# Perceiver block: a smaller first score product, query weights loaded once, layer norms applied behind the projections, and the last two chunks interleaved

## The edit

- Prologue: 4 in place of 8 pairs of warm-up matmuls. Of wq, which lies three times in device memory, one copy is loaded. The keys of chunk 0 are computed in an order that begins with what is ready first, and the transposes for the queries stand between them; ScalarE evicts them. The maximum is taken over 32 keys, with a stack of its own that has only the high part of keys and queries. wv is split by GpSimd (scaling, low part) and ScalarE (high part) in place of VectorE. x and the identity are loaded from ScalarE's queue.
- VectorE centres the rows of x + bo, b2, Wo and W2 during chunks 3 to 8 and puts each mean in a 257th column.
- Last chunks: scores 0 and 1 of chunk 48 stand between the weighted values of chunk 47, and scores 2 and 3 behind them.
- The sum check goes behind the division; its two flags are written while the output projection is made.
- Layer norms 1 and 2: TensorE turns x1 and x2, which are centred already, and the deviation is applied later: by bias rows times the deviation, the mask times 1/deviation, and a factor at the values and at x2.
- Fewer steps to the slots; the transposes of `disp` go into the first expert product. `pe_idle` counts change from 6, 10, 8, 3, 4 to 3, 1, 1, 1, 1, 1, 3, 3, 1.

```diff
...
-        WARM = 8
+        WARM = 4
...
-                sp.dma_start(c_sb[:, 0:EARLY], consts[:, 0:EARLY]).then_inc(pro("consts"), 16)
-            load(sp, s, c, 1)
+                wq_once = wq.rearrange("p e (j s r) -> p e j s r", j=NPAIR, s=NSLOT)[:, :, :, 0, :]
+                for e in range(KT):
+                    sp.dma_start(wq_sb[:, e, :, :], wq_once[:, e, :, :]).then_inc(pro("wq"), 16)
             if first:
                 sp.dma_start(wv_f, wv).then_inc(pro("wv"), 16)
+            load(sp, s, c, 1)
             load(sp, s, c, 2)
             if first:
-                sp.wait_ge(pro("kst_ones_a"), 2)
+                sp.wait_ge(pro("kst_set"), 1)
+                sp.wait_ge(pro("k_first"), 1)
+                sp.dma_start(kst_first[0::STEP, :, :], k_first[:, :, :]).then_inc(pro("kst_first"), 16)
+                sp.wait_ge(pro("kst_set"), 4)
             stack_high(sp, s, c, 0)
+            stack_low(sp, s, c, 0)
             load(sp, s, c, 3)
             stack_high(sp, s, c, 1)
             stack_low(sp, s, c, 1)
...
+                pool_rstd(pool, pro)
             pool_ctx_lo(pool, s, c, 0)
             if first:
-                pool_rstd(pool, pro)
+                pool.wait_ge(pro("wv"), 16)
+                nc.gpsimd.tensor_scalar(wv_f, wv_f, GROWN, None, ALU.mult).then_inc(pro("wv_grown"), 1)
             pool_ctx_lo(pool, s, c, 1)
+            if first:
+                pool.wait_ge(pro("wv_hi"), 1)
+                nc.gpsimd.tensor_tensor(wv_lo[:, :, :], wv_f, wv_hi[:, :, :], ALU.subtract).then_inc(pro("wv_lo"), 1)
             pool_ctx_lo(pool, s, c, 2)
             def body(c):
@@ -475,26 +491,55 @@
                                               start=True, stop=True)
                 mm.then_inc(s("heads_scores"), 1)
...
+        def pe_first_keys(pe):
+
+            def product(m, w, src, e, stop=False):
+                return nc.tensor.matmul(k_ps3[:, m, :], w[:, e, m * P:(m + 1) * P], src[0][:, e, :], start=False,
+                                        stop=stop, skip_group_check=True)
+
+            nc.tensor.matmul(k_ps[:, :], zeros[:, 0:P], zeros[:, :], start=True, stop=False, skip_group_check=True)
+            pe.wait_ge(fast("ctx_hi"), 1)
+            for m in range(KT):
+                pe.wait_ge(pro("wk_hi"), m + 1)
+                for e in range(KT):
+                    product(m, wk_hi, ctx_hi, e)
+                pe.wait_ge(pro("wk_lo"), m + 1)
+                for e in range(KT):
+                    product(m, wk_lo, ctx_hi, e)
+                if m == 0:
+                    pe.wait_ge(pro("consts"), 16)
+                    pe_turn(pe, pro, xn, pro("xn"))
+            pe.wait_ge(fast("ctx_lo"), 1)
+            for m in range(KT):
+                for e in range(KT):
+                    mm = product(m, wk_hi, ctx_lo, e, stop=(e == KT - 1))
+            mm.then_inc(fast("keys"), 1)
...
         def pe_queries(pe):
-            pe.wait_ge(pro("consts"), 16)
-            pe_turn(pe, pro, xn, pro("xn"))
-            pe_clear([0, 1])
             pe.wait_ge(pro("xn_t"), 1)
-            pe.wait_ge(pro("wq"), 16)
+            pe.wait_ge(pro("wq"), 16 * KT)
             for e in range(KT):
-                w = wq_sb[:, e, :].rearrange("p (j s r) -> p j s r", j=NPAIR, s=NSLOT)[:, :, 0, :]
-                mm = nc.tensor.matmul(q_ps, xn_t[:, e, :], w, start=(e == 0), stop=(e == KT - 1))
+                mm = nc.tensor.matmul(q_ps, xn_t[:, e, :], wq_sb[:, e, :, :], start=(e == 0), stop=(e == KT - 1))
             mm.then_inc(pro("q_ps"), 1)
+
+        def pe_first_max(pe):
+
+            for p in range(NPAIR):
+                for a in range(2):
+                    rows = slice(TILE * a, TILE * a + TILE)
+                    mm = nc.tensor.matmul(s_ps[0][:, a * 512 + p * FIRST:a * 512 + (p + 1) * FIRST],
+                                          q_st[rows, p, :], kst_first[rows, p, :], start=True, stop=True)
+            mm.then_inc(fast("heads_scores"), 1)
         def pe_clear(halves):
...
-            if first:
+                pe_first_keys(pe)
                 pe_queries(pe)
-            for m in range(KT):
-                pe_keys(pe, s, c, 1, m)
-            if first:
-                pe.wait_ge(pro("q_rep"), 2)
-                pe_turn_queries(pe, pro)
+                pe.wait_ge(pro("q_first"), 1)
+                pe_turn_queries(pe, pro, q_first, q_tp_first)
+                pe_keys(pe, s, c, 1, 0)
                 pe.wait_ge(pro("q_st_a"), 1)
                 pe.wait_ge(pro("q_st_b"), 1)
-                pe.wait_ge(s("stack0"), 16 * NDMA)
-                pe_max(pe, s, 0, MAXK)
+                pe.wait_ge(pro("kst_first"), 16)
+                pe_first_max(pe)
+                pe_keys(pe, s, c, 1, 1)
                 pe.wait_ge(pro("wv_lo"), 1)
-            for t in range(KEYT):
-                pe_values(pe, s, c, 0, t)
+                pe_values(pe, s, c, 0, 0)
+                pe.wait_ge(pro("q_rep"), 2)
+            else:
+                for k in range(2):
+                    for m in range(KT):
+                        pe_keys(pe, s, c, k, m)
+                pe_values(pe, s, c, 0, 0)
             pe.wait_ge(s("row_max"), 1)
...
             def body(c):
-                for i in (0, 1):
-                    pe_scores(pe, s, c, i)
+                final = c.it is None and c.u == NCH - 1
+                if not final:
+                    for i in (0, 1):
+                        pe_scores(pe, s, c, i)
                 if c.has(AHEAD):
                     for m in range(KT):
                         pe_keys(pe, s, c, AHEAD, m)
                 if c.has(1):
                     for t in range(KEYT):
                         pe_values(pe, s, c, 1, t)
-                for i in (2, 3):
-                    pe_scores(pe, s, c, i)
+                if not final:
+                    for i in (2, 3):
+                        pe_scores(pe, s, c, i)
                 if c.has(-1):
                     for i in (2, 3):
                         pe_weighted(pe, s, Chunk(c.u - 1, c.it), i)
+                if final:
+                    for i in (2, 3):
+                        pe_scores(pe, s, c, i)
                 for i in (0, 1):
+                    if c.it is None and c.u == NCH - 2:
+                        pe_scores(pe, s, Chunk(NCH - 1), i)
...
-            act_ctx_hi(act, s, c, 0)
             if first:
-
-                act.wait_ge(pro("wk"), 16)
+                act.dma_start(x_sb[:, :], x).then_inc(pro("x"), 16)
+                act.dma_start(c_sb[:, 0:EARLY], consts[:, 0:EARLY]).then_inc(pro("consts"), 16)
                 for m in range(KT):
+                    act.wait_ge(pro("wk"), 16)
                     nc.scalar.activation(by_slot(wk_hi, m), by_pair(wk_f, m), ACT.Copy, scale=GROWN)\
                       .then_inc(pro("wk_hi"), 1)
-            act_keys(act, s, c, 0)
-            act_ctx_hi(act, s, c, 1)
-            stack_low(act, s, c, 0)
-            if first:
-                act.wait_ge(pro("q_ps"), 1)
-                nc.scalar.activation(q_rep[:, :, :, 0], q_ps, ACT.Copy).then_inc(pro("q_hi"), 1)
-                act.wait_ge(pro("q_hi"), 1)
-                nc.scalar.activation(q_rep[:, :, :, 2], q_rep[:, :, :, 0], ACT.Copy).then_inc(pro("q_rep"), 1)
-            act_ctx_hi(act, s, c, 2)
-            act_keys(act, s, c, 1)
-            if first:
-                act_queries(act, pro)
+                    if m == 0:
+                        act_ctx_hi(act, s, c, 0)
+                act.wait_ge(pro("xn_t_ps"), 1)
+                nc.scalar.activation(xn_t[:, :, :], s_ps[0][:, 0:D].rearrange("p (e q) -> p e q", e=KT), ACT.Copy,
+                                     scale=SCALE).then_inc(pro("xn_t"), 1)
+                act_ctx_hi(act, s, c, 1)
+                act.wait_ge(s("keys"), 1)
+                nc.scalar.activation(k_first[:, :, :], k_ps3[:, :, 0:FIRST], ACT.Copy, scale=1.0 / GROWN)\
+                  .then_inc(pro("k_first"), 1)
+                act_keys(act, s, c, 0)
+                act.wait_ge(pro("wv_grown"), 1)
+                nc.scalar.activation(wv_hi[:, :, :], wv_f, ACT.Copy).then_inc(pro("wv_hi"), 1)
+                act_queries(act, pro, q_tp_first)
...
+                                     ACT.Copy).then_inc(pro("q_rep"), 1)
+                act_keys(act, s, c, 1)
+                act_ctx_hi(act, s, c, 2)
+            else:
...
-                for b in range(2):
-                    nc.vector.memset(kst[b][:, :, :].bitcast(F32), ONES_FP16).then_inc(pro("kst_ones_a"), 1)
+                nc.vector.memset(kst_first[:, :, :].rearrange("p j k -> p (j k)").bitcast(F32), 0.0).then_inc(pro("kst_set"), 1)
+                for b in range(3):
+                    nc.vector.memset(kst[b][:, :, :].bitcast(F32), ONES_FP16).then_inc(pro("kst_set"), 1)
                 dve.wait_ge(pro("x"), 16)
                 dve_moments(dve, pro, x_sb)
-                dve_key_weights(dve)
+                dve.wait_ge(pro("consts"), 16)
```

(200 more changed lines are left out.)

164 lines of the change are left out of this document (82 added, 82 removed).

## The computation

```python
x   = in x[0]                      # [128, 256];  ctx: [12544, 256], 16 heads of 16
q   = layernorm(x) @ Wq.T; k = ctx @ Wk.T; v = ctx @ Wv.T
x   = x + softmax(0.25 * q k^T per head) v @ Wo.T + bo
n   = layernorm(x)                                  # (x - mean) / sqrt(var + 1e-5)
k, q, v = split(n @ W1 + b1)
x   = x + (tril(q k^T) v per head) @ W2 + b2        # masked, no softmax
n   = layernorm(x)
g   = softmax(n @ wg); e = argmax(g)                # at most 16 rows for each expert
x   = x + g[e] * relu(n @ w1[e]) @ w2[e]            # 0 for rows beyond an expert's 16
```

## Baseline

| what | us |
|---|---|
| median of 3 runs (lowest, highest) | 346.46 (346.03, 347.64) |
| the profiled execution: its time; its span | 345.69; 343.6 |
| busy in the span: PE, ACT, DVE, POOL | 329.0, 249.2, 90.5, 63.2 |
| first scores of chunk 0 start | 17.25 |
| last weighted values end | 295.43 |
| flags of the check written; sums divided | 297.37; 298.00 |
| output projection ends; x1 ready | 301.13; 301.66 |
| x2 ready | 315.46 |
| slots (disp) ready; first expert product starts | 320.45; 322.24 |
| result written by VectorE | 340.37 |

### Its profile

One profiled execution on the slowest core, in us unless ns is written; L12 is line 12 of the kernel. 1 busy time (PEld: TensorE's weight loads), 2 busy tenths in 40 slices (PEclk: granted clock), 3 DMA queues, 4 the chain that ended last, 5 costly groups with the idle time before them and its releaser, 6 DMA issues.

```text
span 343.6 us, 14563 instructions
## 1 busy us (share of the span) xinstructions
PE 329.0 (96%) x6287; PEld 262.1 (76%) x6287; DVE 90.5 (26%) x165; ACT 249.2 (73%) x313; POOL 63.2 (18%) x72
## 2 busy tenths in 40 slices
PE   8699999999999999999999999999999998798895
PEld 4478888888888888888888888888888886555352
DVE  5722121213121313121212121212222221344421
ACT  3498888888889897988888888888888888200120
POOL 6212121212121212121222212121212110010000
PEclk9999999999999999999999999999999999989999
DMA  7449534337463363553633735437333411199200
GB/s 260 137 126 275 158 97 138 112 116 245 121 236 116 114 237 120 168 184 108 243 108 122 229 123 178 175 105 247 104 124 110 125 49 50 22 418 423 122 2 17
DMA packets 32721, 52.93 MB, mean 154 GB/s; under 512 B 3888, under 2 KB 23600, under 8 KB 30640
## 3 DMA queue, kind: packets, MB, share of 16 engines
q1 hardware_dynamic: 32544, 52.33, 45.3%
q10 hardware_dynamic: 144, 0.13, 0.1%
HBM read 33.05 MB, written 0.13 MB: 97 GB/s over the span
## 4 chain that ended last, share of the span: by engine, by line
PE 93%; DVE 3%; ACT 2%; issue 1%; POOL 0%; DVEq 0%; ACTq 0%; POOLq 0%
PE o_ps L459 26%; PE k_ps L407 20%; PE v_ps L423 18%; PE s_ps L444 16%; PE s_ps L1126 2%; PE o_ps L780 2%; PE o_ps L502 2%; ACT weights_f L582 1%; PE k_ps L1145 1%; PE v_ps L1145 1%; PE k_ps L735 1%; PE s_ps L1072 1%; PE s_ps L1171 0%; PE v_ps L1057 0%; DVE chunk_max L636 0%
## 5 line engine op out<-in xcount | busy, mean ns | idle before, releaser
L582 ACT ACTIVATE weights_f<-s_ps 128x1024 f32<-128x1024 f32 x196 | 189.7, 1021 | 40.1 <-PE s_ps L444 40.0
L374 POOL TENSOR_TENSOR ctx_lo<-ctx_f,ctx_hi 128x512 f16<-128x512 f32 x49 | 56.7, 1158 | 216.3 <-ACT ctx_hi L558 216.3
L459 PE MATMUL o_ps<-weights_f,v_st 128*17 128x128 f32 x3136 | 95.1, 273 | 0.0
L619 DVE SCALAR_TENSOR_TENSOR k_lo<-k_ps,k_hi 128x512 f16<-128x512 f32 x49 | 33.9, 692 | 206.3 <-ACT k_hi L564 206.3
L459 PEld LDWEIGHTS o_ps<-weights_f,v_st 128*17 128x17 f32 x3136 | 81.4, 98 | 5.1
L444 PE MATMUL s_ps<-q_st,kst 64*128 64x128 f16 x1568 | 61.4, 217 | 2.3 <-ACT weights_f L582 1.8
L444 PEld LDWEIGHTS s_ps<-q_st,kst 64*128 64x128 f16 x1568 | 44.0, 94 | 23.4 <-issue 17.4
L407 PE MATMUL k_ps<-ctx_hi,wk_hi 128*128 128x256 f16 x196 | 37.9, 275 | 0.0
L423 PE MATMUL v_ps<-wv_hi,ctx_hi 128*128 128x256 f16 x196 | 37.4, 273 | 0.0
L407 PE MATMUL k_ps<-ctx_hi,wk_lo 128*128 128x256 f16 x196 | 37.4, 273 | 0.0
L423 PE MATMUL v_ps<-wv_lo,ctx_hi 128*128 128x256 f16 x196 | 37.4, 273 | 0.0
(11 more groups left out here) (143 smaller groups left out, 124.4 us busy)
## 6 DMA issues: line engine op xcount, KB each, us to landing
m_sb<-in_m SPq DMA_DIRECT2D x16, 1024.0 KB, 5.5
ctx_f<-in_ctx_t SPq DMA_DIRECT2D x49, 256.0 KB, 2.8
kst<-k_hi SPq DMA_DIRECT2D x98, 128.0 KB, 2.1
kst<-k_lo SPq DMA_DIRECT2D x48, 128.0 KB, 2.1
wq_sb<-in_wq SPq DMA_DIRECT2D x1, 768.0 KB, 5.5
w_sb<-in_w SPq DMA_DIRECT2D x1, 768.0 KB, 6.1
m_sb<-in_wk SPq DMA_DIRECT2D x1, 256.0 KB, 2.8
m_sb<-in_wv SPq DMA_DIRECT2D x1, 256.0 KB, 5.6
```

Source lines behind the costliest of these rows:

```text
L374: nc.gpsimd.tensor_tensor(ctx_lo[b][:, :, :], ctx_f[c.parity(k)][:, :, :], ctx_hi[b][:, :, :], ALU.subtract).then_inc(s("ctx_lo"), 1)
L459: mm = nc.tensor.matmul(o_ps[half][PR * j:PR * j + VC, col:col + T], v_st[b][:, t, half * HH + h, :], weights_of(c, i)[:, w:w + T], start= ...
L582: nc.scalar.activation(weights_of(c, i)[:, :], s_ps[i % 2][:, :], ACT.Exp).then_inc(s("weights"), 1)
L619: nc.vector.scalar_tensor_tensor(out=k_lo[b][:, :, :], in0=k_ps3, scalar=1.0 / GROWN, in1=k_hi[b][:, :, :], op0=ALU.mult, op1=ALU.subtract ...
```

## A guess before measuring

TensorE was taken as the limit in the stream, its work there unchanged, so start, end and the serial chain behind count. Savings of 9.2 us, less 1.2 for TensorE's clock, gave net 8.0: 338.5 us, range 335.5 to 342.5.

## On the chip

Faster: a run takes 1.5% less time than it did.

The changed kernel takes 341.53 us (median of 4 runs, 339.89 to 346.97) against 346.25 before. The ratio is 0.9853, 95% interval 0.9814 to 0.9891, that is 5.1 us less (3.8 to 6.4); the medians alone differ by 4.7, since the ratio leaves out the longest of the four runs, which was disturbed. The profiled execution took 339.89 us with a span of 338.0, against 345.69 and 343.6.

A forecast was written before the change was run, and what follows sets the result against it.

The forecast's parts named there:

- Last chunks: End of the stream: interleaving hides most of ScalarE's 0.68 us idle and 1.03 us working alone; 1.4 us less.
- x1 to x2: First layer norm: turning rows at once gives up to 3.5 us, bias rows and deviation cost about 1; 2.3 less.
- TensorE's clock: TensorE runs slowly after a pause and recovers only under work; fewer idle matmuls give 1.2 us back.
- Start of the stream: Prologue: earlier turned rows, one high-part stack and half the keys bring first scores from 17.25 to about 14.3; 3.0 us less.
- Check of the sums: Between sums and division: the check's product and flags leave the path; 0.5 us less after one more idle matmul.
- x2 to the experts: Idle matmuls shrink, two small slot steps go, and experts start without the second copy; 2.0 us less.
- The way to end slower: TensorE stays slow behind the stream, doubling some 27 us of products, about 364 us; slower by over 0.5%: chance 0.05.

## Looking back

### Why the direction was right and the gain too large

A time of 338.5 us was forecast, 8.0 less than before; it became 341.5, 5.1 less by the ratio. The main cause of the shorter time is the start and the end of the stream: the kernel before with only the new prologue and the interleaved last chunks took 342.7 us, 3.5 of the 5.1 us. Everything behind the stream together adds about 1.6 (ratio 0.985 against 0.990), where 3.6 net were forecast. How the gain divides is not sharp: the intervals of the two gains overlap (2.1 to 4.9 and 3.8 to 6.4), and in the profiles of the kernels before and after the stream ends 2.7 us sooner, out of 5.6 us less of span. The step that failed is the layer norm behind the first attention, from x1 to x2: 2.3 us were forecast and 0.57 came. That the time still lies near the forecast is in part luck, as the term for TensorE's clock missed by 2.1 us the other way.

- **Start of the stream: 3.0 forecast, 2.14 in the trace.** The argument was that turning the rows between the first key products, one high-part stack and half the keys bring the first scores to 14.3 us. They came at 15.11. The rows were turned 1.83 us sooner, the maximum fell from 1.23 to 0.69 us, and it ended 3.0 us sooner (12.96 against 15.96). The missing 0.86 was lost behind it: TensorE's products for the values stand before and behind the transposes that need the maximum, so the scores come 2.15 us behind its end and not 1.29. No run tried another order there. Besides, `xn` on VectorE took 1.23 us instead of 0.37, as the new order put it beside GpSimd's `ctx_lo` and on the chain. With `ctx_lo` held back until `xn` was done, `xn` took 0.41, and the next VectorE pair then took 1.61 us (0.72 before that edit) beside `ctx_lo`; the first scores came at 15.40, no sooner. The Trainium skill, page "SBUF — State Buffer", section "SBUF: two separate sides", says that certain VectorE operations and those of GpSimd take turns on a shared port pair, which the one that starts first holds for its whole instruction. The trace agrees in the main: `xn` started 0.06 us behind `ctx_lo` and ended 0.13 us behind it. As it takes 0.37 us alone, part of its work must lie under `ctx_lo`, so the rule does not give the time to the last tenth.
- **Last chunks: 1.4 forecast, 0.73 in the trace** (12.06 to 11.33 us from the same weighted values to the last). The argument was that ScalarE stood idle for 0.68 us and worked alone for 1.03, and that interleaving hides most of both. The first half misread the row: ScalarE was busy with an exponential for all of those 0.68 us. Its exponentials, 1.03 us each, set the end, and the last of them ended 10.65 us behind the same weighted values before and 10.60 after. What shrank is TensorE's work behind it, from 1.41 to 0.73 us.
- **Check of the sums: 0.5 forecast, 0.65 in the trace.** The check was taken out of the path to the divided sums as argued.
- **x1 to x2: 2.3 forecast, 0.57 in the trace.** This is the step that failed, in both its halves. First, the rows were to be turned and used at once. They were turned at once, but ScalarE, which now evicts them, was still coming out of the branch on the check's flag, and TensorE waited 1.46 us for it. With VectorE evicting them the wait was gone, the stretch from x1 to x2 took 11.98 us instead of 13.23, and the kernel 339.4 us. In the kernel before ScalarE's next work was due only at 307 us, so no row showed this latency. Second, the work for the deviation was put at about 1 us and cost 1.44: the stretch from the first projection to x2 took 10.83 us, not 9.39. The first masked query block starts 2.70 us behind the first projection, not 0.75. GpSimd had the deviation ready at 299.26 us, before that projection started at 300.03, so its way to there cost nothing; the chain has the projections of the first half (1.16 us), the turn of the deviation (0.22), the products for the values (0.86) and the bias rows (0.42). Putting the values behind the scores gave back only 0.26 us (11.98 to 11.72), but that edit put the second half's queries and keys, as long as they, in their place. What the bias rows would cost with nothing in front of them was not tried.
- **x2 to the experts: 2.0 forecast.** Up to the first expert product it was 1.84, and 0.44 came back inside the experts, whose products now hold the transposes: 1.4 net. The prediction left out the second number. It also left out 0.8 us of small losses: 0.25 between the output projection and x1, 0.16 inside the stream, 0.40 behind the result.
- **TensorE's clock: 1.2 us were charged, and the profile shows a gain of 0.92** at the output projection (2.04 to 1.12 us). The step had the sign wrong for this execution. The change puts idle matmuls into the pause between stream and projection, and the projection took 1.12 us in all the profiles that have them. Of three profiles without them it took 2.04 us in two, those of the kernel before and of the change without these four, and 1.10 in one, that of the kernel with only the new prologue and last chunks; so they help, but are not the only thing that decides. Without the four the kernel took 341.1, the same time: the wait for ScalarE behind the projection hid the loss. The risk itself was real. In two other executions, with pauses of 1.5 to 1.8 us of TensorE for ScalarE, the granted clock fell to 0.50 behind it, and the stretch from the first projection to x2 took 12.1 and 12.45 us against 10.83; in the profile of the change a pause of 1.69 us was followed by a granted clock of 1.00. The Trainium skill, page "TensorE: Matmul & The Clock Gate", section "What's actually happening", names the two levels, 1.2 and 2.4 GHz, and says that the number of slow matmuls varies from run to run. The trace agrees: the same instructions behind the stream, in the kernel before and in the one with only the new prologue and last chunks, ran at a granted clock of 0.71 and of 1.00 in 297 to 302 us, 44.94 and 43.26 us in all.
- **The way to end slower did not come.** TensorE was not slow for the whole chain behind the stream in any profile, only for stretches of some microseconds. Had it come, the time was put at about 364 us.

### What to carry to other kernels

When work is moved to an engine that was idle at that point, look at when it can run, not only at whether it is free: here ScalarE was idle for 6.46 us and still 1.46 us late, since it was in a branch. Where two engines disturb each other, as `xn` and `ctx_lo` did, follow the whole stretch: moving one operation passed the wait on to the next one. An "issue" piece of a chain is no proof of idle time; look at how busy the engine was in that window, as with ScalarE's 0.68 us. Where one engine works in program order, look at what stands between a result that comes sooner and the work that waits for it: here 0.86 of 3.0 us were lost there. And read a stage of 1 or 2 us from several executions before crediting it to a change, since the granted clock alone moved the same code by 1.7 us.

### What the runs showed of the hardware

- **The return from a data-dependent branch takes long, and not the same on each engine.** From the flag, VectorE, GpSimd and SyncE needed 1.3 to 1.6 us and ScalarE 3.95 (from 3.6 or less to 4.05 in other profiles); it needed 3.64 us with the large loads taken away. No run took the branch out of ScalarE's program, so the branch as the reason is read from the program and the rows. The Trainium skill, page "Runtime: NRT & Kernel Launch", section "Instruction fetch mechanics", says that a taken branch whose target lies outside the prefetched window has to fetch it by DMA first. The trace agrees with it in part: the skipped body is a whole second pass of the stream, and four instruction packets are moved from 297.3 to 298.0 us, before ScalarE comes back at 299.59. But the other three engines were back by 297.20, with no packet shown since the flag. Why ScalarE is the slowest was not tried.
- **Weights and stream data in one queue: the stream can stop.** SyncE's issue of the broadcast of `bo` took 0.81 us in the kernel before, 2.28 in the profile of the change, and 3.39 and 4.06 in two others; in these two TensorE waited 1.3 and 1.4 us for keys issued behind it. In the first of the two the late transfer itself also took 4.84 us to land, against a median of 2.1, so the queue is not shown to be the whole reason.
